# Routing in parts of four tiles, the choice for the last fifteen tiles in attention's first iteration, and a new order of all engines

## The chip, the cores and the metric

The kernel runs on one core of one Trainium2 chip. The metric is the device time of one execution in microseconds, and the time before is the median of three runs. Times of the trace are microseconds from the start of its span.

## The reference, cut to what matters

The input x has 8 sequences of 512 tokens with 256 features, so 4096 tokens. Two layers with a residual follow one another.

- The attention layer normalises x, makes queries, keys and values for 16 heads of 16 features, and attends only among the first 16 rows of each sequence, in up to three iterations in which the query of the next is the query plus the output of the last (with a stop if two outputs are near). All other rows get only the output bias `ob`. Of 32 tiles of 128 tokens, one (tile 0: the first 16 rows of all 8 sequences) depends on the attention; the other 31 need only x + `ob`.
- The feed-forward layer normalises x again and computes router scores, `sigmoid(x @ router_weight.T)`, for 32 experts. With a bias added, the experts are taken in four groups of eight; a group's score is the sum of its two best, the two best groups stay, and in them the four best experts of the token are chosen. Their scores, normalised and times 2.5, weigh the four expert outputs `down(silu(gate(x)) * up(x))`. A shared expert of twice the width is added for every token.

```python
grp = sfc.reshape(T, N_GROUP, E // N_GROUP)
group_scores = lax.top_k(grp, 2)[0].sum(-1)
_, gidx = lax.top_k(group_scores, TOPK_GROUP)
...
tmp = jnp.where(smask > 0, sfc, 0.0)
_, topk_idx = lax.top_k(tmp, TOP_K)
```

## The kernel before, in words

The program has a first stage (to about 180 us), a loop over units, and an end that adds expert rows to x and stores it.

**Tiles and steps.** Tiles 1 to 31 are worked in order as steps n = 0 to 30, and tile 0, which comes out of the attention, is step 31.

**Items of the first stage.** The work of the first stage is cut into items, each a letter with a number. The tables `FILL_PE`, `FILL_ACT` and `FILL_DVE` say which items each engine (TensorE, ScalarE, VectorE) does, in that order, before each of 23 steps of the attention, and after the last one (entry 23). An engine is an in-order queue: an item that waits holds up all that is behind it. The order is written out by hand in these tables.

- T: ScalarE normalises a tile, TensorE turns it with two transposes. L: ScalarE copies the turned tile out of PSUM, TensorE makes the router's logits. B: ScalarE copies eight late tiles' logits. C: ScalarE's sigmoid over a routing part. Z: a table load for silu by itself.
- R: VectorE's pieces of one routing part (`chosen`, `slots_of`): six pieces choose the experts, TensorE counts ranks (X), and pieces 7 and 8 give the slot number of each token's row (`slot_i`). Behind piece 7 of one part stand the counts of the early table. Parts are `PARTS`: tiles 1 to 8, 9 to 16, 17 to 31, and tile 0.
- S: ScalarE stages a tile, four copies of its normalised rows with their ids, in `xg`, a ring of four tiles. POOL then issues four indirect DMAs, called moves here, of the 128 rows of a copy each, to `slots_dram`, sorted by expert. A staged place is free again when the move out of it has landed. Until step `NARROW` (24) the ring has four places, after it two, as the loop needs the others.
- G, U, D: gate, up and down products of the shared expert for four tiles and one half of its width (D: for two tiles). On ScalarE G is the silu and D the copy out of PSUM, on VectorE U is their product. A: VectorE adds the copied pair to x.
- N: bias, statistics and inverse roots of a group of tiles. P: masks of the attention's weights. K, V, Y: the early table, which says which expert and which rows the first 32 units have.

**The attention's steps.** Entry 0 stands ahead of the turn of its input, entries 1 to 3 ahead of projection, local weights, keys and values, entries 4 to 9, 10 to 15 and 16 to 20 ahead of the steps of the three iterations, 21 and 22 ahead of the output. ScalarE takes part with one copy (entry 5), the exponential (E) and another copy in each iteration.

**The loop.** A unit is 128 sorted rows of one expert: SP loads them, TensorE turns them, then gate and up, silu on ScalarE, product on VectorE, down, a copy, and POOL scatters 128 rows to `pairs_dram`. 137 units (`FIXED`) are always run. VectorE stages each unit's weights. Loads use eight places of `xg` in units 0 to 23, and sixteen after that. A load into a place of `xg` waits first for all moves out of it: units 0 to 7 for the last moves of ring places 0 and 1, unit 24 for the last ones of places 2 and 3. Unit 32 (`EARLY`) and later wait for tile 0's move. ScalarE stages some last tiles inside the loop, ahead of a unit's silu (`STAGE_IN_LOOP`). POOL issues some scatters between its last moves (`SOON`).

**Weights.** SP loads expert weights over the space of the turned tiles, as shared-expert items free it: the last ones wait for product U15 of TensorE and for add A11 of VectorE (`KEPT_IN_XNT`).

**POOL's roots.** Early inverse roots run on POOL, among constants that it makes (`inverse_root`, `ROOTS`); VectorE and TensorE wait for the number of constants (`N_CONSTS`).

## Time and profile before

| | |
|---|---|
| median of three runs | 442.29 us (439.11, 442.29, 444.08) |
| profiled execution, span | 441.1 us |
| TensorE busy | 363.4 us (82%) |
| VectorE busy | 303.3 us (69%) |
| POOL busy | 301.9 us (68%) |
| ScalarE busy | 238.5 us (54%) |
| chain that ended last | PE 63%, DVE 15%, DMA 9%, issue 4%, ACT 3%, POOL 3% |
| units run | 137 |

The profile gives the profiled execution by its span, from the first to the last instruction of the program; its own time with what lies around the span is not listed apart, and the median of the runs is 1.2 us above the span. Busy shares are averages over stages with different limits. The chain follows each step back to what released it. PE is TensorE, DVE VectorE, ACT ScalarE, SP the engine that issues most DMAs. L1192 is the gate and up product of a unit, L1205 its down product, L1016 and L1067 the shared expert's products, L756 a move, L766 a scatter, L841 a staging, L913 a unit's silu, L1179 the turn of a unit's rows.

### The profile page before, as it was taken

To read this page: it belongs to the slowest core of one execution; us is meant where nothing else is said; L and a number is where in the kernel's file an instruction comes from. 1 tells how busy PE (TensorE), PEld (TensorE's weight loads), DVE (VectorE), ACT (ScalarE), POOL (GpSimd) and SP (SyncE) were. 2 spreads that over 40 slices of the span, in tenths; PEclk is the share of its full clock that TensorE was granted. 3 is DMA by queue.
4 is the path that set the end of the run, shared out by engine and by line. 5 is a ranking of instruction groups with operands and counts; after the bars stand their busy time and mean duration, and the time that the engine had idled before them with its cause. 6 is when DMAs were issued, how large, how long until landed. Compare 5 with 4: busy or idle time off the path is not lost.

```text
span 441.1 us, 9457 instructions
## 1 busy us (share of the span) xinstructions
PE 363.4 (82%) x2368; PEld 295.4 (67%) x2368; DVE 303.3 (69%) x1097; ACT 238.5 (54%) x612; POOL 301.9 (68%) x438
## 2 busy tenths in 40 slices
PE   0468899999788898799959999999999999999200
PEld 0354666757346455588849899999989989998200
DVE  3669995963997965367524468885477847887847
ACT  1454693578564656557725566556555656655100
POOL 5511888677887887877878777777777776666300
PEclk9999996999999999999989999999999999999855
DMA  7990233432228968778965885652798898997796
GB/s 168 250 332 24 90 115 115 155 119 92 111 103 330 397 243 273 266 234 274 291 200 170 274 241 152 186 173 97 255 308 282 293 328 278 340 292 250 264 309 214
DMA packets 47033, 98.01 MB, mean 222 GB/s; under 512 B 8697, under 2 KB 30846, under 8 KB 45696
## 3 DMA queue, kind: packets, MB, share of 16 engines
q1 hardware_dynamic: 33968, 62.70, 45.9%
q0 software_dynamic: 12720, 34.62, 21.1%
q8 instruction: 23, 0.38, 0.4%
q14 instruction: 34, 0.28, 0.2%
q10 hardware_dynamic: 288, 0.03, 0.1%
HBM read 53.93 MB, written 44.57 MB: 223 GB/s over the span
## 4 chain that ended last, share of the span: by engine, by line
PE 63%; DVE 15%; DMA 9%; issue 4%; ACT 3%; POOL 3%; SPq 1%; POOLq 0%; DVEq 0%; ACTq 0%
PE two_banks L1192 24%; PE two_banks L1205 12%; PE two_banks L1016 7%; PE two_banks L1179 6%; PE two_banks L1067 5%; DMA loopb<-slots_dram 3%; PE two_banks L971 3%; DVE x_sb L1816 3%; DMA slots_dram<-loopb,slot_i 2%; PE two_banks L965 2%; DMA gu_w<-pairs_dram 1%; DMA pairs_dram<-routing,loopb 1%; POOL pairs_dram L766 1%; PE two_banks L1151 1%; DVE loopb L1599 1%
## 5 line engine op out<-in xcount | busy, mean ns | idle before, releaser
L756 POOL DMA_INDIRECT slots_dram<-loopb,slot_i x128 | 129.0, 1008 | 49.3 <-issue 25.4
L1192 PE MATMUL two_banks<-routing,staged_w 128*128 128x128 f32 x1096 | 145.8, 276 | 0.1
L1192 PEld LDWEIGHTS two_banks<-routing,staged_w 128*128 128x128 f32 x1096 | 134.1, 193 | 0.4 <-ACT routing L908 0.4
L1205 PE MATMUL two_banks<-dn_w,routing 128*128 x274 | 83.3, 386 | 1.5 <-DVE routing L1802 1.3
L1802 DVE TENSOR_TENSOR routing<-routing,two_banks 128x128 f32<-128x128 f32 x137 | 39.1, 286 | 65.6 <-ACT routing L913 59.2
L1842 DVE COPY staged_w<-gu_w 128x512 f32 x137 | 62.2, 455 | 15.7 <-issue 12.4
L913 ACT ACTIVATE routing<-two_banks 128x128 f32<-128x128 f32 x137 | 38.0, 277 | 57.6 <-PE two_banks L1192 57.5
L1016 PE MATMUL two_banks<-gu_w,sgu_w 128*128 128x512 f32 (+1 forms) x128 | 63.1, 624 | 3.1 <-DVE loopb L1599 2.3
L1179 PE MATMUL two_banks<-ident,loopb 128*128 128x128 f32 x274 | 52.9, 275 | 10.3 <-DMA loopb<-slots_dram 8.9
L908 ACT ACTIVATE routing<-two_banks 128x256 f32<-128x256 f32 x137 | 52.0, 380 | 13.3 <-PE two_banks L1179 13.3
L766 POOL DMA_INDIRECT pairs_dram<-routing,loopb x44 | 45.7, 1038 | 17.4 <-issue 15.3
L1179 PEld LDWEIGHTS two_banks<-ident,loopb 128*128 128x128 f32 x274 | 38.0, 142 | 26.0 <-DMA loopb<-slots_dram 10.7
L1205 PEld LDWEIGHTS two_banks<-dn_w,routing 128*128 128x128 f32 x274 | 41.8, 193 | 3.4 <-issue 3.0
L766 POOL DMA_INDIRECT pairs_dram<-routing,stats x33 | 35.0, 1059 | 9.7 <-issue 7.3
L841 ACT ACTIVATE loopb<-x_sb,shift,rstd 128x1024 f32<-128x1024 f32 x32 | 39.5, 1234 | 2.8 <-DMA slots_dram<-loopb,slot_i 2.7
L1016 PEld LDWEIGHTS two_banks<-gu_w,sgu_w 128*128 128x128 f32 x128 | 24.0, 203 | 25.2 <-issue 18.4
L923 ACT ACTIVATE routing<-two_banks 128x256 f32<-128x256 f32 x77 | 29.6, 384 | 13.9 <-PE two_banks L1205 13.9
L965 PE MATMUL two_banks<-ident,gu_w 128*128 128x128 f32 x62 | 14.8, 337 | 22.2 <-POOL gu_w L736 15.9
L1067 PE MATMUL two_banks<-sdn_w,loopb 128*128 128x256 f32 x124 | 30.2, 386 | 3.2 <-ACT gu_w L880 1.3
L965 PEld LDWEIGHTS two_banks<-ident,gu_w 128*128 128x128 f32 x62 | 9.8, 183 | 28.5 <-POOL gu_w L736 15.8
L1067 PEld LDWEIGHTS two_banks<-sdn_w,loopb 128*128 128x128 f32 x124 | 22.6, 190 | 8.5 <-issue 3.5
L766 POOL DMA_INDIRECT pairs_dram<-sgu_w,loopb x20 | 20.0, 999 | 8.2 <-issue 7.5
(302 smaller groups left out, 514.6 us busy)
## 6 DMA issues: line engine op xcount, KB each, us to landing
loopb<-slots_dram SPq DMA_DIRECT2D x137, 128.5 KB, 2.8
routing<-pairs_dram SPq DMA_DIRECT2D x14, 512.0 KB, 5.3
loopb<-pairs_dram SPq DMA_DIRECT2D x10, 512.0 KB, 4.4
slots_dram<-blank SPq DMA_DIRECT2D x33, 136.0 KB, 27.1
gu_w<-in_gate_up SPq DMA_DIRECT2D x2, 2048.0 KB, 10.7
gu_w<-pairs_dram SPq DMA_DIRECT2D x8, 512.0 KB, 7.8
gu_w<-in_gate_up SPq DMA_DIRECT2D x6, 512.0 KB
x_sb<-in_x SPq DMA_DIRECT2D x2, 1024.0 KB, 13.9
```

The source lines that it names most:

```text
L756: pool.indirect_dma_start(out=slots_dram, out_offset=bass.IndirectOffsetOnAxis(ap=slot_i[:, at:at + 1], axis=0), in_=xg[:, r, :] if n < TT ...
L766: pool.indirect_dma_start(out=pairs_dram, out_offset=bass.IndirectOffsetOnAxis(ap=(kept_ids[:, u:u + 1] if u < KEPT else xg[:, place_of(u) ...
L841: act.activation(rows_of[:, :, 0:D], x_sb[:, t, :].unsqueeze(1).to_broadcast([P, TOPK, D]), ACT.Identity, bias=shift[:, t:t + 1], scale=rs ...
L908: act.activation(xT[:, u % 2], turn_ps[u % 2], ACT.Copy).then_inc(xT_ready, 1)
L913: act.activation(silu[:, u % 2, 0:I], bank[2 + u % 2][:, 0:I], ACT.Silu).then_inc(silu_done, 1)
L1016: ins = pe.matmul(o[:, 0:n], weights[:, m, c, :], xnT[:, 4 * q:4 * q + n // P, c, :], start=(c == 0), stop=(c == KC - 1))
L1067: ins = pe.matmul(pair_y_ps[:, i, :], pair_hid[:, m, t:t + P], sdn_w[:, m, :], start=(m == 0), stop=(m == 1))
L1179: ins = pe.transpose(turn_ps[u % 2][:, c, :], xg[:, place_of(u), c * P:(c + 1) * P], ident[:, :])
L1192: ins = pe.matmul(bank[2 + u % 2][:, m * P:(m + 1) * P], staged_w[:, u % 2, c, m * I:(m + 1) * I], xT[:, u % 2, c, :], start=(c == 0), sto ...
L1205: ins = pe.matmul(y_ps(u), hid[:, u % 2, 0:P], w, start=True, stop=True)
L1802: dve.tensor_tensor(hid[:, u % 2, 0:I], silu[:, u % 2, 0:I], bank[2 + u % 2][:, I:2 * I], ALU.mult).then_inc(hid_ready, 1)
L1842: dve.tensor_copy(staged_w[:, u % 2].rearrange("p c i -> p (c i)"), gu_w[:, bass.ds(ids[first][u % EIDS], 1)].rearrange("p a c i -> p (a c ...
```

## The change

The first routing part is cut in two: tiles 1 to 4 and 5 to 8. With that come a third array of resets, new PSUM places for logits and ranks, and waits for the third part where two parts had the second. POOL makes 25 constants, then the root of tiles 1 to 4, then the masks, the root of tiles 5 to 8 and the rest; the root of tiles 9 to 16 moves to VectorE. VectorE adds the bias of the next group of tiles before it makes the last group's shift. The turns of late tiles use two PSUM banks. The ring has four places until step 25. The shared down weights are loaded ahead of the attention's weights. The three tables are written anew: S25 to S27 stand ahead of the loop, and S28 to S31 at units 0, 3, 6 and 9; the choice for tiles 17 to 31 (R3 now) stands in entries 4 to 9.

```diff
@@ -48,12 +48,13 @@
 CAP_TILES = CAP // P
 USED_MOST = (PAIRS + E * (P - 1)) // P
 GROUPS_OF_TILES = [(1, 5), (5, 9), (9, 17), (17, 25), (25, 32)]
-PARTS = [(1, 9), (9, 17), (17, 32)]
+PARTS = [(1, 5), (5, 9), (9, 17), (17, 32)]
 HALVES = [(0, 16), (16, 32)]
 OUT_GROUPS = [(1, 9), (9, 17), (17, 21), (21, 25), (0, 1), (25, 28), (28, 30), (30, 32)]
 LOADS = TT - 24
...
-N_CONSTS = 34
+N_CONSTS = 36
+N_FIRST_CONSTS = 25
@@ -66,7 +67,7 @@
-NARROW = 24
+NARROW = 26
...
@@ -132,12 +133,12 @@
-assert STAGES[:2] == [PARTS[0][1] - 1, PARTS[1][1] - 1] and STAGES[3] == BEFORE_END and DONE_BY[3] < FIXED
+assert STAGES[:2] == [PARTS[1][1] - 1, PARTS[2][1] - 1] and STAGES[3] == BEFORE_END and DONE_BY[3] < FIXED
-STAGE_IN_LOOP = {0: 25, 2: 26, 5: 27, 8: 28, 11: 29, 15: 30, 18: 31}
+STAGE_IN_LOOP = {0: 28, 3: 29, 6: 30, 9: 31}
@@ -146,7 +147,7 @@
-ROOTS = [1, 1, *GROUPS_OF_TILES[0:3]]
+ROOTS = [1, 1, *GROUPS_OF_TILES[0:2]]
...
@@ -154,84 +155,86 @@
-    "T0 L0 T1 T2 T3 T4 L1 T5 L2 T6 L3 L4 T7 L5 L6 L7 T8 G0 X0 T9 T10 U0 L8 L9",
-    "T11 G1 T12 T13 T14 L10 U1 T15 L11 L12 L13 L14 L15 D0 T16 T17 G2 T18 U2",
-    "D1 T19 G3 T20 T21 L16 L17 T22 L18",
-    "T23 U3 L19 G4 L20 D2 L21 L22 X1 L23",
-    "D3 U4 T24",
-    "T25 G5 T26",
-    "U5 G6 T27 D4 T28",
-    "U6 L24 L25 L26 D5",
-    "T29",
-    "L27 T30",
-    "G7",
-    "L28 L29 L30 U7",
+    "T0 T1 L0 T2 L1 T3 L2 L3 T4 T5 L4 T6 L5 T7 L6 L7 X0 G0 U0 T8 T9 L8 T10 L9 T11 L10 G1 T12 L11 X1 T13 L12 U1 "
+    "T14 L13 T15 L14 L15 D0 G2 U2 D1 G3 U3 X2 G4",
+    "D2 T16 T17 D3",
+    "L16 L17 T18 T19 U4 L18 L19",
+    "T20 T21 G5 L20 L21 T22 T23 U5 L22 L23 T24 T25 L24 L25",
+    "T26 T27 G6 L26 L27",
+    "T28 T29 D4 L28 L29 T30 D5 L30 U6 G7 U7 G8",
-    "G8 U8 D6 D7 G9 X2 U9 G10",
+    "D6 D7 U8",
+    "G9",
+    "X3 U9",
+    "D8 D9 G10 U10",
-    "D8",
-    "D9",
-    "U10",
+    "G11",
+    "U11",
+    "D10 D11 G12 U12",
-    "G11 G12 U11",
-    "",
-    "Y0 D10",
-    "U12",
-    "D11 G13 U13 G14 T31 D12 L31 U14 D13 G15 U15 D14 D15",
+    "G13",
+    "U13",
+    "G14",
+    "U14",
+    "G15",
+    "Y0 D12 D13",
+    "U15",
+    "T31 D14 L31 D15",
-    "T0",
-    "L0 T1",
-    "T2 L1 T3 L2 T4 L3 T5 T6 L4 T7 L5 L6 L7 C0 S0 S1 T8 T9 T10 T11 L8 G0 L9 T12 T13 L10 L11 S2 L12 T14 L13 S3 T15 "
-    "L14 G1 L15 T16 T17 L16 T18 L17 Z0 C1 G2 L18 D0 T19 S4 T20 T21 T22 L19 D1 S5 L20 Z1 L21 L22 T23 G3 L23 T24 "
-    "S6 D2 S7 S8 Z2 B0 T25 T26 G4 L24 D3 L25 T27 G5 L26 T28 S9 L27",
-    "S10 T29",
-    "D4 T30 L28 E0",
-    "L29",
-    "D5 S11 G6 L30",
-    "S12 G7 S13 B1 C2",
-    "S14 G8 D6 D7 S15",
-    "S16 G9 E1",
-    "S17 G10",
-    "D8",
-    "S18",
-    "S19 G11",
-    "D9 E2",
-    "S20 G12 D10",
-    "S21 S22",
-    "D11 G13 T31 G14 L31 D12 S23 C3 Z3 D13 G15 S24 D14",
-    "D15",
+    "T0 T1 L0 T2 L1 T3 L2 L3 T4 C0 T5 L4 T6 L5 T7 L6 L7 C1 S0 S1 S2 S3 G0 T8 T9 L8 T10 L9 T11 L10 T12 L11 G1 T13 "
+    "L12 S4 T14 L13 T15 L14 L15 C2 S5 D0 G2 S6 D1 G3 S7 G4 S8 T16 T17 D2 L16 L17 T18 T19 D3 L18 L19 S9 T20 T21 L20 "
+    "L21 T22 T23 S10 L22 L23 T24 T25 B0 G5 L24 L25 T26 T27 S11 L26 L27 G6 T28 T29 S12 D4 L28 L29 T30 D5 L30 B1 C3 "
+    "G7 S13 S14",
+    "G8",
+    "D6 E0",
+    "D7 S15 S16",
+    "G9 S17",
+    "D8 D9 G10 S18",
+    "S19",
+    "G11",
+    "E1",
+    "D10 D11 G12 S20",
+    "S21",
+    "G13 S22",
+    "",
+    "G14",
+    "E2",
+    "",
+    "D12 D13 S23 S24",
+    "G15 S25",
+    "T31 L31 D14 C4 Z0 D15 S26 S27",
-    "R0 R0 N6 R0 R0 R0 R0 P0 P1 P2 R0 R0 N0 U0 N1 N2 U1",
-    "N3 N4 N5 R1 R1 R1",
-    "R1 R1 R1 U2 U3",
-    "R1",
-    "U4 R1",
+    "R0 R0 R0 R0 R0 R0 P0 R0 R0 N1 N2 R1 R1 R1 U0 R1 R1 R1 P1 P2 R1 R1 U1 N3 R2 R2 R2 U2 R2 R2 R2 N4 U3 R2 R2 N5",
+    "N6",
+    "N7 U4 N8",
+    "R3 R3 U6 R3",
+    "R3 R3 U7",
+    "U8 R3",
+    "A1",
+    "R3 R3 U9 A2",
+    "A3 A4",
+    "U10",
+    "A5",
+    "U11",
+    "A6",
+    "U12",
+    "A7",
+    "U13",
+    "A8",
-    "",
-    "U6",
-    "A1",
-    "R2 R2 U7 R2",
-    "R2 R2 R2 U8",
-    "A2",
-    "R2 U9 R2 A3",
-    "A4",
-    "",
-    "",
-    "U10",
-    "A5 A6",
-    "K0 U11 A7",
-    "",
-    "V0 A8 U12",
-    "U13 A9 A10 A11 R3 R3 U14 R3 U15 R3 R3 R3",
+    "K0 A9",
+    "U14",
+    "V0 A10",
+    "U15 A11 R4 R4 R4 R4 R4 R4",
...
@@ -307,7 +310,8 @@
-        resets = [by_expert(2 * sum(spans), 0), by_expert(2 * sum(spans), 0), by_expert(2 * sum(spans) - spans[1], 2)]
+        resets = [by_expert(2 * sum(spans), 0), by_expert(2 * sum(spans), 0)] + [
+            by_expert(2 * sum(spans) - spans[1], k) for k in (2, 3)]
...
@@ -492,11 +496,11 @@
-        early_turn_ps = [bank[0 if n % 2 == 0 and n < LATE_TURNS else 7][:, 0:D].rearrange("p (c t) -> p c t", c=KC)
-                         for n in range(TT)]
-        logit_ps = [bank[4], bank[5]]
+        turn_banks = [0 if n % 2 == 0 and n < LATE_TURNS else 1 if n % 2 and LATE_TURNS < n < TT - 1 else 7 for n in range(TT)]
+        early_turn_ps = [bank[turn_banks[n]][:, 0:D].rearrange("p (c t) -> p c t", c=KC) for n in range(TT)]
+        logit_ps = [bank[4], bank[6], bank[5]]
-        rank_ps = [bank[1][:, 0:8 * E], bank[1][:, 8 * E:16 * E], bank[1][:, 0:15 * E], bank[5][:, D:D + E]]
+        rank_ps = [bank[1][:, 0:4 * E], bank[1][:, 4 * E:8 * E], bank[1][:, 8 * E:16 * E], bank[1][:, 0:15 * E], bank[5][:, D:D + E]]
...
@@ -536,8 +540,8 @@
+                    sp.dma_start(sdn_w[:, :, :], sh_down).then_inc(shared_w_in, 16)
-            sp.dma_start(sdn_w[:, :, :], sh_down).then_inc(shared_w_in, 16)
...
@@ -624,7 +628,7 @@
-            last = PARTS[1][1] - 2
+            last = PARTS[2][1] - 2
...
@@ -710,16 +714,6 @@
-            const(pool.memset(batch_mask[:, :, :], 0.0))
-            for g in range(4):
-                q = batch_mask[32 * g:32 * g + 32]
-                const(pool.affine_select(q[:, 0, :], q[:, 0, :], [[0, ROWS]], ALU.is_ge, MASKED, base=ROWS - 1,
-                                         channel_multiplier=-1))
-                const(pool.affine_select(q[:, 1, :], q[:, 1, :], [[0, ROWS]], ALU.is_ge, MASKED, base=-ROWS,
-                                         channel_multiplier=1))
-            const(pool.tensor_copy(ident_b[:, :], ident[:, :]))
-            const(pool.tensor_copy(vals.rearrange("p g (j n) -> p (g j) n", j=4)[:, :, 4 * HD:],
-                                   quad_mask[:, :].unsqueeze(1).to_broadcast([P, 16, 4])))
@@ -729,15 +723,25 @@
-            inverse_root(ROOTS[2])
+            for k in (0, 2, 3):
+                const(pool.memset(resets[k], 1.0))
+                const(pool.memset(resets[k][:, :, 0:1], 0.0))
-            for k in (0, 2):
-                const(pool.memset(resets[k], 1.0))
-                const(pool.memset(resets[k][:, :, 0:1], 0.0))
-            assert made[0] == N_CONSTS
-            for what in ROOTS[3:]:
-                inverse_root(what)
+            assert made[0] == N_FIRST_CONSTS
+            inverse_root(ROOTS[2])
+            const(pool.tensor_copy(ident_b[:, :], ident[:, :]))
+            const(pool.memset(batch_mask[:, :, :], 0.0))
+            for g in range(4):
+                q = batch_mask[32 * g:32 * g + 32]
+                const(pool.affine_select(q[:, 0, :], q[:, 0, :], [[0, ROWS]], ALU.is_ge, MASKED, base=ROWS - 1,
+                                         channel_multiplier=-1))
+                const(pool.affine_select(q[:, 1, :], q[:, 1, :], [[0, ROWS]], ALU.is_ge, MASKED, base=-ROWS,
+                                         channel_multiplier=1))
+            inverse_root(ROOTS[3])
+            const(pool.tensor_copy(vals.rearrange("p g (j n) -> p (g j) n", j=4)[:, :, 4 * HD:],
+                                   quad_mask[:, :].unsqueeze(1).to_broadcast([P, 16, 4])))
...
@@ -950,16 +954,17 @@
-            turned = [0]
+            turned = []
-                turned[0] = n + 1
+                if n == LATE_TURNS + 1:
+                    pe.wait_ge(slots_ready, 3)
+                elif n >= 2:
+                    pe.wait_ge(xnT_ready, [m for m in turned if turn_banks[m] == turn_banks[n]][-1] + 1)
-                    pe.wait_ge(xnT_ready, n)
-                elif n >= 2:
-                    pe.wait_ge(xnT_ready, n - 1)
+                turned.append(n)
...
@@ -974,7 +979,7 @@
-                    pe.wait_ge(xnT_ready, turned[0])
+                    pe.wait_ge(xnT_ready, [m for m in turned if turn_banks[m] == 7][-1] + 1)
...
@@ -993,12 +998,12 @@
-                    if part == 1:
+                    if part == 2:
-                    elif part:
+                    elif part == 3:
...
@@ -1092,7 +1097,7 @@
-            pe.wait_ge(scores_done, 2)
+            pe.wait_ge(scores_done, 3)
...
@@ -1542,13 +1547,12 @@
-                a, b = GROUPS_OF_TILES[3 + k // 3 % 2]
-                if k in (0, 3):
-                    add_bias(3 + k // 3)
-                elif k in (1, 4):
-                    moments(3 + k // 3)
-                elif k == 6:
-                    shifts(*GROUPS_OF_TILES[2])
+                g = 2 + k // 3
+                a, b = GROUPS_OF_TILES[g]
+                if k % 3 == 0:
+                    add_bias(g)
+                elif k % 3 == 1:
+                    moments(g)
...
@@ -1558,6 +1562,7 @@
+                    dve.wait_ge(consts_made, N_CONSTS)
...
@@ -1603,9 +1608,9 @@
-                        if (j, taken_of[j]) == (1, 7):
+                        if (j, taken_of[j]) == (2, 7):
-                        elif (j, taken_of[j]) == (2, 7):
+                        elif (j, taken_of[j]) == (3, 7):
...
@@ -1647,16 +1652,18 @@
+            add_bias(1)
-            statistics(1)
+            moments(1)
+            ask_root(*GROUPS_OF_TILES[1])
-            statistics(2)
+            add_bias(2)
-            dve.wait_ge(consts_made, N_CONSTS)
+            dve.wait_ge(consts_made, N_FIRST_CONSTS)
@@ -1848,8 +1855,8 @@
-                        next_of(3)
-                        next_of(3)
+                        next_of(4)
+                        next_of(4)
```

## Rows read from the trace of the kernel before

**Rows 1.** Chain of waits of the loop, in time: start, length (us), what.
```profile
220.24 0.89 PE two_banks L1192 x8
...
223.37 2.43 DMA slots_dram<-loopb,slot_i
...
229.29 1.71 PE two_banks L1192 x8
...
232.07 0.89 PE two_banks L1192 x8
...
236.71 0.89 PE two_banks L1192 x8
...
244.20 0.89 PE two_banks L1192 x8
```

**Rows 2.** Timeline of ScalarE: start, length (us), engine, line, operation, idle before.
```profile
110.20 1.28 ACT L818 ACT_TABLE_LOAD   x1
...
166.84 1.23 ACT L841 ACTIVATE loopb<-x_sb,shift,rstd 128x1024 f32<-128x1024 f32 x1
...
182.07 0.26 ACT L913 ACTIVATE routing<-two_banks 128x128 f32<-128x128 f32 x1
...
185.05 1.24 ACT L841 ACTIVATE loopb<-x_sb,shift,rstd 128x1024 f32<-128x1024 f32 x1 [0.86 <-DMA slots_dram<-loopb,slot_i]
```

**Rows 3.** Timeline of POOL: moves of rows, columns as before.
```profile
41.95 2.99 POOL L756 DMA_INDIRECT slots_dram<-loopb,slot_i  x1 [14.73 <-DVE slot_i L1392]
...
133.81 1.15 POOL L756 DMA_INDIRECT slots_dram<-loopb,slot_i  x1 [1.76 <-DVE slot_i L1392]
...
174.05 0.96 POOL L756 DMA_INDIRECT slots_dram<-loopb,slot_i  x1 [0.19 <-issue]
```

**Rows 4.** Timeline of VectorE: routing parts, statistics and attention, columns as before.
```profile
19.59 2.28 DVE L1281 TENSOR_TENSOR x_sb<-x_sb,row_sb 128x2048 f32<-128x2048 f32 x1
...
28.34 0.42 DVE L1318 TENSOR_TENSOR routing<-routing,row_sb 128x256 f32<-128x256 f32 x1 [2.70 <-ACT routing L818]
...
37.04 0.16 DVE L1565 TENSOR_REDUCE staged_w<-local_sb 128x2 f32<-128x32 f32 x1
...
39.47 0.41 DVE L1385 TENSOR_TENSOR routing<-two_banks,first_slot 128x256 f32<-128x256 f32 x1
...
41.55 2.28 DVE L1281 TENSOR_TENSOR x_sb<-x_sb,row_sb 128x2048 f32<-128x2048 f32 x1
...
51.23 0.68 DVE L1662 COPY routing<-two_banks 128x512 f32<-128x512 f32 x1
...
88.81 0.41 DVE L1731 TENSOR_TENSOR routing<-two_banks,row_sb 128x256 f32<-128x256 f32 x1
...
112.78 0.66 DVE L1318 TENSOR_TENSOR routing<-routing,row_sb 128x480 f32<-128x480 f32 x1
...
118.81 0.19 DVE L1355 TENSOR_SCALAR small<-small 128x60 f32<-128x60 f32 x1
...
124.72 1.23 DVE L1375 TENSOR_TENSOR_SCAN gu_w<-gu_w 128x512 bf16<-128x512 bf16 x1
...
129.09 0.65 DVE L1385 TENSOR_TENSOR routing<-two_banks,first_slot 128x480 f32<-128x480 f32 x1
```

**Rows 5.** Busy time by stretch: window, length, each engine's busy us (instructions), granted clock, DMA.
```profile
51.20:88.80 37.60, 35.02 (x160) 24.75 (x161) 30.76 (x132) 21.85 (x45) 29.66 (x54) 0.91 0.36 127
88.80:159.80 71.00, 63.54 (x362) 38.86 (x361) 52.11 (x206) 46.57 (x79) 57.75 (x103) 1.00 0.53 205
```

**Rows 6.** Timeline of TensorE: shared expert's down product and the next operation.
```profile
83.27 1.89 PE L1067 MATMUL two_banks<-sdn_w,loopb 128*128 128x256 f32 x8
85.00 1.88 PE L1016 MATMUL two_banks<-gu_w,sgu_w 128*128 128x512 f32 x4
```

**Rows 7.** Busy time by stretch, with the clock granted to TensorE, columns as in rows 5.
```profile
66.00:68.00 2.00, 1.33 (x10) 1.09 (x10) 1.86 (x22) 0.58 (x3) 1.62 (x5) 0.97 0.21 81
68.00:70.00 2.00, 1.93 (x9) 1.93 (x10) 1.93 (x9) 0.50 (x2) 2.00 (x4) 0.50 0.35 128
```

3 lines of the change are left out of this document (2 added, 1 removed).

## The prediction, made before the changed kernel was run

> **What bounds the kernel now.** I read the chain of waits first, in order of time. From about 180 us to the end of the expert loop it is one line, TensorE's gate and up matmuls of one unit after another: units 24 and 27 stand at 232.07 and 236.71, so a unit costs 1.547 us [rows 1]. 137 units at that pace are fixed work that the change does not touch. What can move is when unit 0 starts and what interrupts the pace. The same rows show two interruptions: 220.24 to 229.29 holds two units and 5.96 us of waiting, 229.29 to 232.07 another 1.2, 236.71 to 244.20 (four units) 1.3, and in front of them stand POOL's moves of rows to slots_dram, whose landing takes 2.43. The loop's load of unit 24 needs tile step 30's move, that of unit 32 needs step 31's. So POOL's moves are the second bound. ScalarE adds one: its staging at 185.05 waited 0.86 for a move to land [rows 2].
>
> Next I read POOL's timeline [rows 3]. Its first move starts at 41.95 after 14.73 idle, because slot numbers of the first part were late. It then runs almost without rest, but at 133.81 it is released by slot numbers again, those of the last fifteen tiles. From there to 174.05 it issues 31 moves further, 1.30 each: 5.2 us per tile, four moves. Everything POOL does for steps 16 to 31 hangs on 133.8 (called Q below), not on 41.95. Between the two it needs 83 us for 16 tiles and has 92.
>
> **What the change does to Q.** VectorE makes the slot numbers, so I add up its queue. Terms [rows 4]: choosing eight tiles 8.7 (28.34 to 37.04), preparing attention's weights 2.4 (to 39.47), their slots 2.1 (to 41.55), then bias, two U products and statistics of eight tiles 9.7 (to 51.23, attention's first copy): 2.3 for the bias in the row, 0.6 each U, so 6.1 for the statistics. Choosing fifteen tiles is 12.5: 6.0 with one U from 112.78 to 118.81, then to the end of the scan at 125.95, less that U. Eight to fifteen is 0.54 per tile, so four tiles cost 6.5; bounds are half of eight tiles and all of them, 4.4 and 8.7. Their slots are 1.35 (half of 2.1 to all of it).
>
> *Up to attention's copy.* The new step 0 holds three parts, two groups' statistics and four U. It starts at about 18.6 where the row has 19.59: POOL makes the first two roots before the masks now, an estimate that I bound by 0 and 2 us. Sum: 2.3 bias + 7.85 + 2.4 + 6.1 + 7.85 + 2.4 (four U) + 8.4 (next group) + 12.2 (eight tiles, slots, early counts) = 49.5, so 68.1, and 69 with a 1 us wait for U1. Before it was 51.2. The first slot numbers come at 18.6 + 2.3 + 6.5 + 1.3 + 1.35 = 30.1, so POOL starts 12 us earlier. That costs nothing and gains nothing by itself: POOL has spare time before Q.
>
> *Up to the first iteration.* In the stretch from 51.2 to 88.8 VectorE was busy 30.8 [rows 5]; less the second part's 12.2 and its U's, some 18 are attention's own and the last group's statistics. With U4, U5 and A0 that is 20 now. I add 5 for waits on TensorE (its projection stands behind T16, T17, D3; T16 waits for the shift made last in step 0, and T17 now for the third part's slot numbers, made just before it). So keys and values are there at about 94.6. Here is the new wait. R3 stands ahead of iteration 0 on VectorE and needs sigmoid C3, and C3 needs L30, which TensorE has in step 5, behind the keys: matmul 0.7, D4 and D5 at 1.73 each (83.27 to 85.00) [rows 6], ScalarE's copies between them 2.2, T28 to L30 some 2.3, a table load of 1.28 [rows 2] and the sigmoid 0.6: about 10. VectorE idles meanwhile, and everything of the attention is queued behind it. R3 starts at 105; three pieces with U6 are 6.0; iteration 0 begins at 111. Before, it was 88.81 [rows 4].
>
> *Up to Q.* Now by the pieces of the first iteration as it ran before. Query and head roots 4.3 (115.4); two more pieces and U7 5.8 (121.2), and TensorE's D6 waits for that U7, having run dry at about 114; scaling 2.0 (123.3); D6, D7 with a copy between and U8 (127.0); transposes, copy and value matmuls (130.7); rank X3 1.9; slots 3.8 (129.09 to 133.5, less a U) [rows 4]: **Q is 136.4**, later than 133.8. All that the first part gained is lost there. With no wait but that for C3 Q would be 127; these are my two ends, and I take the later, as its waits follow from the order of the queues.
>
> **From Q to the loop.** Five edits matter together. The moves' ring keeps four places up to step 25 (NARROW 26); S25 to S27 go ahead of the loop; S28 now stands at unit 0, before its gate, and waits for step 26 to land. S23 stands in step 21, behind D13. TensorE's work from Q to D13 is 14 whole items of 1.72, three narrow ones of 1.35, the table's turn and two iterations of some 4 us each: 37 us with no gap, S23 done at 175.5. I follow the queues: D8 waits for U9 (137), D9, G10, U10 delay iteration 1 to 145; its value matmuls stand behind D10, D11, G12, U12 (163); iteration 2 ends at 179; Y0, D12 and D13 end at 183; S23, 1.35 with its ids (1.23 in the row of 166.84) [rows 2], at 185. In the stretch from 88.8 on TensorE was busy 63.5 of 71 [rows 5]; here it would be 37 of 47, hence less dense. POOL has done step 22 at Q + 7 x 5.2 = 172.8 and starves 12 us. Steps 23 to 26 take 20.8, landing 2.4, S28 1.35: the first gate at **209.5**. Before it was at 182.07 [rows 2]: 27.4 later. SP's loads of weights 26 to 31 also wait longer (for A11, now behind U15), but end before that; SP's first row loads need steps 24 and 25, and are inside it too.
>
> What comes back: with moves done before units 24 and 32 the 5.96, 1.2 and 1.3, about 1.0 of staging, and up to 2.8 in small stalls at later units, when POOL's scatters are less behind: 12.3 at most, 9.5 at least. The rest goes together: order of the biases, a third array of resets, banks of turns, sh_down ahead of attention's weights in SP's queue, which are used after 69. VectorE's 49.5 us hide it, and without that cover it would cost 0 to 2 us. Sum: 441.1 + 27.4 - 12.3 = 456.2 for the span; the median of the runs shown lies 1.2 above this execution's span, and I keep that: **457 us**.
>
> **Clock.** From 66 to 68 TensorE was busy 1.33 of 2 us, and from 68 to 70 it was granted 0.50, the 1.2 GHz level [rows 7]. It kept work of some 7 us at half speed, a loss of about 3.4. The new order lets TensorE stand for longer: about 6 us ahead of D6, and pieces while VectorE waits for C3. The Trainium skill (TensorE: Matmul & The Clock Gate, Part 1) says that idling halves this clock and that sustained work brings it back; the row agrees. By it the sum would be larger; I count none in 457, since in those places TensorE often waits for VectorE anyway.
>
> **Rivals.**
> 1. Dense TensorE from Q on: Q 136.4, S23 at 175.5, gate at 200, +17.9 - 12.3: 448. For it, TensorE's 90% before; against it, four D's that each wait for ScalarE. Chance 0.17.
> 2. No wait but C3's: Q 127, S23 at 167, gate 191.6: +9.5 - 12.3, so 439.5. Chance 0.13.
> 3. Faster: POOL is never starved and Q falls. Gate = Q + 11 x 5.2 + 2.4 + 1.35 = Q + 61. It decides at Q = 129, with S23 by 165: gate 190, 1% gained. At Q = 125: gate 186, 434 us. For it: slot numbers have been POOL's largest wait. Against it: the C3 chain. Chance 0.12.
> 4. Two more half-speed stretches of 3.4 on the path: 464. The two intervals of no work named above are the places. Chance 0.08. The rule of the Trainium skill (TensorE: Matmul & The Clock Gate, Part 1) would bring this about.
> 5. The first part gains nothing (its sigmoid is late): POOL starts near 41 as now. Q stays where it was forecast, so 457 again; counted with the forecast.
>
> Forecast with 5: 0.5. A measurement of this kernel, whose three runs differ by 1.1%, tells about 1% from no change. Faster by over 1%: rival 3 and a third of rival 2, 0.16. Within: the rest of 2 and a bit of 1, 0.12. Slower: 0.72. The range, 439 to 467, leaves out rival 3, half of rival 2 and some of the top, about 0.2 in all; its lower end is rival 2's, its upper the forecast with 9.5 for 12.3, rival 4 and rounding.
>
> **What would show it.** First move near 30; VectorE's first attention copy near 69; an idle VectorE of about 10 us released by the sigmoid ahead of R3; POOL idle ahead of step 13 (waiting for S13, behind G7), ahead of step 16 until about 136, and ahead of step 23; ScalarE's staging at unit 0 released by a move; no gap at units 22 to 32. If slots of the last fifteen tiles come before 129, or S23 before 166, the forecast is wrong; likewise if the gate of unit 0 comes before 191 or the stalls at units 22 to 32 remain.

## The result, and the profile after

The changed kernel takes **471.74 us** (median of four runs, 470.76 to 472.76) against 442.78 for the kernel before (four runs, 439.11 to 444.08): a ratio of 1.0681, 95% interval 1.0619 to 1.0742. It is slower, as forecast, but by 29 us and not by 15: 457 was too low, and 471.74 lies above the range. The profiled execution has a span of 469.0 us and took 470.76. Its lines have moved by a few: L1197 is the gate and up product (L1192 before), L760 a move, L845 a staging, L917 a unit's silu, L1604 a U on VectorE, L1072 a D on TensorE, L1669 attention's first copy, L1738 the first operation of an iteration, L1397 slot numbers.

VectorE's timeline, columns as in [rows 4]:

```profile
48.73 0.69 DVE L1604 TENSOR_TENSOR loopb<-loopb,two_banks 128x512 f32<-128x512 f32 x1 [1.74 <-PE two_banks L1021]
...
57.66 0.69 DVE L1604 TENSOR_TENSOR loopb<-loopb,two_banks 128x512 f32<-128x512 f32 x1 [1.61 <-PE two_banks L1072]
...
72.63 0.69 DVE L1669 COPY routing<-two_banks 128x512 f32<-128x512 f32 x1
...
80.91 0.35 DVE L1672 TENSOR_SCALAR routing<-two_banks,col_sb 128x128 f32<-128x128 f32 x1 [5.67 <-PE two_banks L1105]
...
111.13 0.66 DVE L1323 TENSOR_TENSOR routing<-routing,row_sb 128x480 f32<-128x480 f32 x1 [11.23 <-ACT routing L822]
...
117.17 0.42 DVE L1738 TENSOR_TENSOR routing<-two_banks,row_sb 128x256 f32<-128x256 f32 x1
...
137.73 0.69 DVE L1604 TENSOR_TENSOR loopb<-loopb,two_banks 128x512 f32<-128x512 f32 x1 [8.39 <-PE two_banks L1021]
...
146.85 0.22 DVE L1397 TENSOR_SCALAR slot_i<-top 128x60 int32<-128x60 f32 x1
```

Attention's copy, at 51.23 before [rows 4], comes at 72.63. VectorE then idles 5.67 us for the projection, 11.23 us for sigmoid C3 ahead of the choice, 8.39 us for U8's product. Iteration 0 begins at 117.17 (88.81 before), and the slot numbers of the last fifteen tiles are written at 146.85.

TensorE's timeline of two places ahead of which it stood, 3.87 and 5.04 us, and its stretches with the granted clock (columns as in [rows 6] and [rows 5]):

```profile
73.41 0.93 PE L970 MATMUL two_banks<-ident,gu_w 128*128 128x128 f32 x4 [3.87 <-ACT gu_w L813]
74.47 3.62 PE L1072 MATMUL two_banks<-sdn_w,loopb 128*128 128x256 f32 x8
77.89 2.91 PE L1105 MATMUL two_banks<-routing,dn_w 128*128 128x128 f32 x24
...
127.35 3.78 PE L1072 MATMUL two_banks<-sdn_w,loopb 128*128 128x256 f32 x8 [5.04 <-DVE loopb L1604]
131.91 3.75 PE L1072 MATMUL two_banks<-sdn_w,loopb 128*128 128x256 f32 x8 [0.78 <-ACT gu_w L884]
```

```profile
72.00:76.00 4.00, 2.40 (x8) 1.69 (x9) 3.14 (x6) 3.09 (x7) 3.62 (x5) 0.83 0.28 104
...
128.00:132.00 4.00, 3.22 (x9) 2.09 (x7) 1.30 (x2) 0.82 (x2) 0.96 (x2) 0.50 0.19 70
132.00:136.00 4.00, 4.00 (x9) 3.07 (x10) 0.00 (x0) 3.27 (x5) 0.00 (x0) 0.50 0.00 0
```

The same eight products took 1.89 us in the kernel before [rows 6]. Here D3, D6 and D7 take 3.62, 3.78 and 3.75, and from 128 to 136 the granted clock is 0.50.

TensorE stood in other places too: 2.82 us ahead of G7 and G8 at 115.12 (clock 0.63 from 116 to 120), and 4.34 us ahead of tile 0's turn T31. The clock then fell for the last products of the first stage and the first units of the loop. First the changed kernel, then the stretch of the kernel before in which its loop starts:

```profile
203.30 0.44 PE L970 MATMUL two_banks<-ident,staged_w 128*128 128x128 f32 x2 [4.34 <-ACT staged_w L808]
```

```profile
204.00:228.00 24.00, 16.25 (x62) 13.15 (x61) 8.75 (x47) 11.66 (x24) 21.01 (x38) 0.58 0.66 217
```

```profile
180.00:192.00 12.00, 11.02 (x85) 9.85 (x84) 5.90 (x28) 7.22 (x21) 9.67 (x19) 1.00 0.64 212
```

POOL's timeline, the moves ahead of which it idled, and ScalarE's, the stagings of steps 23 and 28 and the first gate:

```profile
31.55 1.23 POOL L760 DMA_INDIRECT slots_dram<-loopb,slot_i  x1 [12.55 <-ACT loopb L847]
...
119.04 0.96 POOL L760 DMA_INDIRECT slots_dram<-loopb,slot_i  x1 [12.21 <-ACT loopb L847]
...
141.20 0.96 POOL L760 DMA_INDIRECT slots_dram<-loopb,slot_i  x1 [12.23 <-ACT loopb L847]
...
147.35 0.96 POOL L760 DMA_INDIRECT slots_dram<-loopb,slot_i  x1 [1.28 <-DVE slot_i L1397]
...
174.32 0.96 POOL L760 DMA_INDIRECT slots_dram<-loopb,slot_i  x1 [6.26 <-ACT loopb L847]
...
198.44 0.96 POOL L760 DMA_INDIRECT slots_dram<-loopb,slot_i  x1 [8.98 <-ACT loopb L847]
```

```profile
196.33 1.23 ACT L845 ACTIVATE loopb<-x_sb,shift,rstd 128x1024 f32<-128x1024 f32 x1
...
220.15 1.24 ACT L845 ACTIVATE loopb<-x_sb,shift,rstd 128x1024 f32<-128x1024 f32 x1 [5.73 <-DMA slots_dram<-loopb,slot_i]
...
221.39 0.25 ACT L917 ACTIVATE routing<-two_banks 128x128 f32<-128x128 f32 x1
```

POOL starts 10 us earlier than before [rows 3] and then starves four times, for ScalarE's stagings of steps 13, 15, 20 and 23. The first gate (ScalarE's silu of unit 0) is at 221.39 (182.07 before [rows 2]), 39.3 later. The gate and up products of the first and of the last unit, in the kernel before and in the changed one:

```profile
180.65 1.16 PE L1192 MATMUL two_banks<-routing,staged_w 128*128 128x128 f32 x8
...
408.97 1.05 PE L1192 MATMUL two_banks<-routing,staged_w 128*128 128x128 f32 x8
```

```profile
214.76 2.05 PE L1197 MATMUL two_banks<-routing,staged_w 128*128 128x128 f32 x8 [0.76 <-ACT routing L912]
...
438.06 1.05 PE L1197 MATMUL two_banks<-routing,staged_w 128*128 128x128 f32 x8
```

So 29.1 us, the whole difference, are there when the loop ends. Counted from the first gate the loop gave back 10.2, counted from the first unit's products 5.0, as the gate's wait for S28 lies between the two. The gaps at units 22 to 32 [rows 1] are gone.

One execution of the first run under 5 (465.60 us) was in a slower state, 1.6% above the fastest of its kernel, and is left out of its median below.

### The profile page after: what moved, and what is told of

Its sections match the earlier page's. It is cut to its first block, busy times and chain, and to the rows that moved or that the text cites. A ratio compares the mean times of both kernels' runs of the same rounds, so it can differ in the third digit from the quotient of the medians.

```text
span 469.0 us, 9500 instructions
## 1 busy us (share of the span) xinstructions
PE 375.4 (80%) x2370; PEld 303.6 (65%) x2370; DVE 310.3 (66%) x1139; ACT 239.3 (51%) x610; POOL 297.1 (63%) x439
## 4 chain that ended last, share of the span: by engine, by line
PE 45%; DMA 3%; DVE 3%; issue 2%; POOL 1%; ACT 0%; POOLq 0%; SPq 0%; DVEq 0%; ACTq 0%
PE two_banks L1197 25%; PE two_banks L1210 12%; PE two_banks L1184 6%; DVE x_sb L1823 3%; DMA pairs_dram<-routing,loopb 1%; DMA gu_w<-pairs_dram 1%; POOL pairs_dram L770 1%; DMA slots_dram<-loopb,slot_i 1%; PE two_banks L1030 0%; PE two_banks L1080 0%; PE two_banks L1037 0%; POOLq L784 0%; DVEq L286 0%; ACT sdn_w L927 0%; SPq L627 0%
## 5 line engine op out<-in xcount | busy, mean ns | idle before, releaser
L760 POOL DMA_INDIRECT slots_dram<-loopb,slot_i x128 | 127.6, 997 | 82.7 <-ACT loopb L847 59.6
L1197 PE MATMUL two_banks<-routing,staged_w 128*128 128x128 f32 x1096 | 147.8, 279 | 0.8 <-ACT routing L912 0.8
L1197 PEld LDWEIGHTS two_banks<-routing,staged_w 128*128 128x128 f32 x1096 | 136.3, 195 | 1.2 <-ACT routing L912 1.1
L1849 DVE COPY staged_w<-gu_w 128x512 f32 x137 | 63.0, 461 | 11.0 <-issue 10.9
L1021 PE MATMUL two_banks<-gu_w,sgu_w 128*128 128x512 f32 (+1 forms) x128 | 65.1, 644 | 5.7 <-DVE loopb L1604 5.7
L917 ACT ACTIVATE routing<-two_banks 128x128 f32<-128x128 f32 x137 | 37.9, 277 | 60.2 <-PE two_banks L1197 59.8
L770 POOL DMA_INDIRECT pairs_dram<-routing,loopb x44 | 44.7, 1015 | 21.0 <-issue 20.4
L1072 PE MATMUL two_banks<-sdn_w,loopb 128*128 128x256 f32 x124 | 37.5, 455 | 10.9 <-DVE loopb L1604 7.6
L1021 PEld LDWEIGHTS two_banks<-gu_w,sgu_w 128*128 128x128 f32 x128 | 25.3, 211 | 29.6 <-issue 19.7
L845 ACT ACTIVATE loopb<-x_sb,shift,rstd 128x1024 f32<-128x1024 f32 x32 | 39.4, 1232 | 5.7 <-DMA slots_dram<-loopb,slot_i 5.7
L1072 PEld LDWEIGHTS two_banks<-sdn_w,loopb 128*128 128x128 f32 x124 | 26.7, 226 | 18.3 <-DVE loopb L1604 8.3
L813 ACT ACTIVATE gu_w<-x_sb,shift,rstd 128x256 f32<-128x256 f32 x31 | 17.5, 594 | 18.7 <-DVE shift L1279 11.5
```

Of the source, the lines that this page charges most:

```text
L760: pool.indirect_dma_start(out=slots_dram, out_offset=bass.IndirectOffsetOnAxis(ap=slot_i[:, at:at + 1], axis=0), in_=xg[:, r, :] if n < TT ...
L770: pool.indirect_dma_start(out=pairs_dram, out_offset=bass.IndirectOffsetOnAxis(ap=(kept_ids[:, u:u + 1] if u < KEPT else xg[:, place_of(u) ...
L845: act.activation(rows_of[:, :, 0:D], x_sb[:, t, :].unsqueeze(1).to_broadcast([P, TOPK, D]), ACT.Identity, bias=shift[:, t:t + 1], scale=rs ...
L917: act.activation(silu[:, u % 2, 0:I], bank[2 + u % 2][:, 0:I], ACT.Silu).then_inc(silu_done, 1)
L1021: ins = pe.matmul(o[:, 0:n], weights[:, m, c, :], xnT[:, 4 * q:4 * q + n // P, c, :], start=(c == 0), stop=(c == KC - 1))
L1072: ins = pe.matmul(pair_y_ps[:, i, :], pair_hid[:, m, t:t + P], sdn_w[:, m, :], start=(m == 0), stop=(m == 1))
```

## The experiments

Medians below are of 4 runs, of 3 for the first run under 5, of 10 for three variants of the kernel before and of 6 for run 4. Each set spreads over 2 to 7 us, so a difference under about 2 us is not told apart by the times; where the profile of the run tells it, that is said. "Stalls" are the time from the first unit's products to the last one's, less 136 times 1.546 us, a unit's pace in both kernels where nothing stalls: 18.1 before, 13.0 after.

**1. The choice behind iteration 0's query** (VectorE's entries 4 to 7).

```diff
-    "R3 R3 U6 R3", "", "R3 R3 U7", "U8 R3",
+    "U6", "", "R3 R3 R3 U7", "R3 R3 U8 R3",
```

> VectorE's first pieces of the choice of the last fifteen tiles (R3, which wait for sigmoid C3) are put two places later, behind iteration 0's query and behind its probabilities, in place of ahead of both; the number of pieces is the same. Theory: C3's wait stood ahead of everything of the attention; now VectorE does the query in it, so the probabilities come some 6 us earlier, the last fifteen tiles' slot numbers at about 141 in place of 147.1, POOL's step 16 with them, and the time falls by 4 to 6 us, to 466 to 468. Rival: the choice and its wait are needed before the slot numbers anyway, so what iteration 0 gains the choice gives back: slot numbers stay at 146 to 148, time within 2 us.

Measured: 464.95 us (ratio to the kernel before 1.0537, 1.0466 to 1.0609), 6.8 less. VectorE's timeline:

```profile
110.92 0.42 DVE L1738 TENSOR_TENSOR routing<-two_banks,row_sb 128x256 f32<-128x256 f32 x1
...
138.80 0.22 DVE L1397 TENSOR_SCALAR slot_i<-top 128x60 int32<-128x60 f32 x1
```

The query comes 6.2 us earlier, the slot numbers 8.1, the first gate 6.6 (214.81). The place of the choice, in front of everything of the attention, cost about 7 us; part of that is D7, which came back to full speed here (1.96 us for 3.75), while D6 stayed at 3.78.

**2. TensorE kept busy.** Forty transposes of the identity ahead of D6; then, in a second run, 32 more ahead of T16.

```diff
+    if j == 6:
+        for _ in range(40):
+            pe.transpose(bank[7][:, 0:P], ident[:, :], ident[:, :])
     pe.wait_ge(pair_hid_ready, 2 * q + 2)
second run, besides
+    if j == 16:
+        pe.wait_ge(xnT_ready, 16)
+        for _ in range(32):
+            pe.transpose(bank[7][:, 0:P], ident[:, :], ident[:, :])
     turn(j)
```

> Forty 128x128 transposes of the identity matrix, into a bank that nobody reads, stand on TensorE ahead of the wait of D6 for U7; the result is unchanged. Theory: in the changed kernel TensorE stood for 5.04 us ahead of D6, and D6 and D7 then ran at a granted 0.50 (3.78 and 3.75 us for what takes 1.73 elsewhere); with the interval filled they take about 1.75 each, so U8, the probabilities behind it and the slot numbers come 3 to 4 us earlier: time 467 to 469. Rival: these products lie beside VectorE's and ScalarE's work, so even at full speed the slot numbers stay at 146 to 147 and the time within 1 us; or the transposes last past 126.6 us and the time rises by as much.

> As the run with forty transposes ahead of D6, and 32 more ahead of the turn T16 in step 1, where TensorE of the changed kernel stood for 3.87 us and D3 then took 3.62 in place of 1.89 us. Theory: half speed cost time in both places; D3 takes 1.9 and the projection starts 1.5 to 2 us sooner, so attention and the logits up to C3 come 2 us earlier and the time falls by 2 more: 466.5 to 468.5. Rival: what the projection gains is lost in the wait for C3, whose chain of turns, logits and ScalarE's copies sets iteration 0: the time stays at 469 to 471; or the transposes themselves last past the end of the wait and the time rises.

Measured: 469.63 (1.0656, 1.0595 to 1.0716) and 466.56 (1.0527, 1.0444 to 1.0609), 2.1 and 5.2 less. TensorE's timeline of the second, and one of its stretches:

```profile
74.10 1.97 PE L1079 MATMUL two_banks<-sdn_w,loopb 128*128 128x256 f32 x8
75.90 2.84 PE L1112 MATMUL two_banks<-routing,dn_w 128*128 128x128 f32 x24
...
125.29 1.99 PE L1079 MATMUL two_banks<-sdn_w,loopb 128*128 128x256 f32 x8 [0.52 <-DVE loopb L1611]
128.06 1.97 PE L1079 MATMUL two_banks<-sdn_w,loopb 128*128 128x256 f32 x8 [0.78 <-ACT gu_w L884]
```

```profile
128.00:132.00 4.00, 3.94 (x16) 2.76 (x17) 0.17 (x1) 3.42 (x5) 0.00 (x0) 1.00 0.00 0
```

D3, D6 and D7 (L1079 here) take 1.97 to 1.99, the clock is 1.00, and work that does nothing made the kernel faster. The slot numbers come at 143.25 and 140.95 in place of 146.85, the first gate at 217.68 and 215.38: in these two places half speed cost 6.0 us up to the gate. The pause ahead of T31 was not filled, and the clock is 0.50 again from 206 to 218 in the second run.

**3. Step 23 staged earlier.**

```diff
-    "G14", "E2", "", "D12 D13 S23 S24", "G15 S25", "T31 L31 D14 C4 Z0 D15 S26 S27",
+    "S23 G14", "E2", "S24 S25", "D12 D13", "G15 S26", "T31 L31 D14 C4 Z0 D15 S27",
```

> ScalarE stages tile step 23 ahead of D13 and steps 24 to 27 as much earlier; nothing else moves. Theory: the first gate of the loop is set by S28, S28 by the move of step 26, and that by the move of step 23, which in the changed kernel starts at 198.4 us although POOL ended step 22 at 189.6, because S23 stood behind D13 on ScalarE (196.3). With S23 early, POOL goes on at about 190 and the gate comes 7 to 9 us sooner: 221.4 to about 213.5, time 471.7 to 463 to 465. Rival: the start of the loop is set by the attention's end, the weights behind A11 or the first row loads, and S28 only lies beside them: the gate stays at 219 to 221, time within 2 us.

Measured: 468.13 (1.059, 1.0539 to 1.064), 3.6 less and not 7 to 9. POOL's move, TensorE and ScalarE at the start of the loop:

```profile
190.68 0.96 POOL L760 DMA_INDIRECT slots_dram<-loopb,slot_i  x1 [0.19 <-issue]
```

```profile
216.57 2.05 PE L1197 MATMUL two_banks<-routing,staged_w 128*128 128x128 f32 x8 [3.63 <-issue]
```

```profile
215.00 1.24 ACT L845 ACTIVATE loopb<-x_sb,shift,rstd 128x1024 f32<-128x1024 f32 x1 [0.87 <-DMA slots_dram<-loopb,slot_i]
...
218.66 0.28 ACT L917 ACTIVATE routing<-two_banks 128x128 f32<-128x128 f32 x1 [2.31 <-PE two_banks L1197]
```

POOL goes on without a rest and S28 waits only 0.87, but the gate now waits for unit 0's products, which stood 3.63 us. The profile names no releaser for that, but VectorE's timeline, and TensorE's a little earlier, show one:

```profile
210.62 0.19 DVE L1323 TENSOR_TENSOR routing<-routing,row_sb 128x32 f32<-128x32 f32 x1 [5.85 <-ACT routing L822]
...
216.04 0.77 DVE L1849 COPY staged_w<-gu_w 128x512 f32 x2 [0.74 <-issue]
```

```profile
204.82 3.62 PE L1072 MATMUL two_banks<-sdn_w,loopb 128*128 128x256 f32 x8
```

The products read weights that VectorE copies, and start 0.53 us behind that copy, as in the changed kernel (214.23 and 214.76). The copy stands behind tile 0's choice, which waited 5.85 us for its sigmoid C4, and that stands behind D14, here at half speed (3.62). Two paths end within 3 us of each other; shortening one gains the distance to the other.

**4. No staging ahead of unit 0.**

```diff
-STAGE_IN_LOOP = {0: 28, 3: 29, 6: 30, 9: 31}
+STAGE_IN_LOOP = {3: 28, 6: 29, 9: 30, 12: 31}
```

> The stagings of steps 28 to 31 stand at units 3, 6, 9 and 12 of the loop in place of 0, 3, 6 and 9, so that no staging stands ahead of the gate of unit 0. Theory: that gate waits for S28, which waits 5.73 us for the move of step 26 to land; without it the gate comes 3 to 5 us earlier (216.5 to 218.5), and the moves of steps 28 to 31 are late by less than what they have to spare before units 24 and 32: time 467 to 469. Rival: the start is then bound by what stands just behind, the row loads of units 0 and 1 and their turns (unit 0's rows landed for a turn that had waited to 212.6, unit 1's turn waited 4.97 us beyond its pace): the time stays within 2 us, and stalls of a few us come at units 1 to 3 or 24 in place of the gate's.

Measured: 472.31 (1.0717, 1.0665 to 1.0768), no gain. In its profile the gate stands at 216.80, 4.6 sooner, and the stalls are 9.7; that execution was the fastest of its six, so the profile does not settle how much of this is kept.

**5. The edits together.** Runs 1 and 3 with the first transposes, and then with both groups.

> Three edits of earlier runs together: S23 to S27 staged earlier, the choice of the last fifteen tiles behind iteration 0's query, and the forty transposes ahead of D6. Alone they gave 3.6, 6.8 and 2.1 us against 471.7. Theory: the choice and the clock act on the attention and the slot numbers, S23 on the moves from there to the gate; they lie one behind the other, so they add up: 471.7 - 12.5 = 459, the first gate at about 208. Rival: each of them ends at the next of several paths that lie within 3 us of each other (with S23 early the gate of unit 0 waited for the attention's end and for weights at 218.7, not for a move), so together they give what the largest gave, 464 to 466.

> All edits that helped, together: steps 23 to 27 staged earlier (alone 3.6 us), the choice of the last fifteen tiles behind iteration 0's query (6.8), the transposes ahead of D6 and of T16 (5.2). Theory: these are separate causes on one path, so they add up: 471.7 - 15.6 = 456, and what is left over the kernel before, about 14 us, is the later start of attention (copy at 72.6 in place of 51.2 us) less the stalls saved. Rival: with the start of the loop bound by the attention's end and its weights, the three only replace one another: 459 to 461, as the three edits without the second group of transposes gave 460.

Measured: 459.44 (1.0352, 1.0249 to 1.0454) and 458.61 (1.036, 1.0268 to 1.0451). The first is what the sum gave (459). The second lies between the theory (456) and the rival (459 to 461), nearer to the rival; the times do not tell the two runs apart, though the gate comes 3.0 sooner in the second. ScalarE of the second:

```profile
206.93 0.28 ACT L917 ACTIVATE routing<-two_banks 128x128 f32<-128x128 f32 x1 [1.29 <-PE two_banks L1204]
```

The gate is now 14.5 us sooner than in the changed kernel and still 24.9 later than before; the stalls are 10.7. The gate waits for unit 0's products, and these (204.85) follow VectorE's copy of their weights (204.32), the second path of run 3. Together the edits bring 13.1 of the 29 us.

**6. POOL's first moves held back** until the second part's slot numbers.

```diff
-pool.wait_ge(slots_ready, 1 + [a <= t < b for a, b in PARTS].index(True))
+pool.wait_ge(slots_ready, max(2, 1 + [a <= t < b for a, b in PARTS].index(True)))
```

> POOL's first moves wait until the slot numbers of tiles 5 to 8 are there as well, so POOL starts near 47 in place of 31.5 us; nothing else differs from the changed kernel. Theory: the 10 us by which the four-tile part lets POOL start sooner than before buy nothing, as POOL stands for 12 us ahead of step 13 and for 12 ahead of step 15 anyway: time within 1.5 us of 471.7. Rival: POOL's queue is the bound and these 15 us come through to the moves of steps 16 to 26: time up by 8 to 15 us.

Measured: 485.0 (1.0947, 1.0856 to 1.1039), 13.3 more, with POOL's first move at 46.95. The theory fell. ScalarE and VectorE:

```profile
55.56 1.24 ACT L845 ACTIVATE loopb<-x_sb,shift,rstd 128x1024 f32<-128x1024 f32 x1 [10.41 <-DMA slots_dram<-loopb,slot_i]
```

```profile
84.31 0.68 DVE L1669 COPY routing<-two_banks 128x512 f32<-128x512 f32 x1
```

The rival had the size, but not the way: it is not POOL's queue that passes the delay on, but ScalarE's. S4 needs the place of step 0, stands among the turns and logits of step 0 and waits 10.41 us for that move; sigmoid C2, the third part's choice and attention's copy (84.31) are behind it. So in this order the early first part is needed.

**7. The third part's choice behind attention's copy.** R2 and what hangs on it moved to entries 1 to 3 of VectorE, TensorE's products and turns with them; VectorE's list, cut:

```diff
-    "... R1 R1 U1 N3 R2 R2 R2 U2 R2 R2 R2 N4 U3 R2 R2 N5", "N6", "N7 U4 N8", "U5 A0", "R3 R3 U6 R3", "", "R3 R3 U7", "U8 R3",
+    "... R1 R1 U1", "N3 U2 N4", "R2 R2 R2 R2 R2 R2", "N5 U3 R2 R2 N6 U4 N7", "N8 U5 A0 U6", "", "R3 R3 R3 U7", "R3 R3 U8 R3",
```

> The changed kernel with the choice of tiles 9 to 16 (R2, with N3 to N5, U2, U3) taken out of VectorE's step 0 and put behind attention's first copy and its projection, TensorE's and ScalarE's items that hang on it moved along, and the choice of the last fifteen tiles behind iteration 0's query as in the run before; the four parts stay. Theory: what costs most in the change is not the four-tile part, nor any one wait, but that VectorE does three parts ahead of attention (copy at 72.6 in place of 51.2 us) while it idles later (5.7 us ahead of the projection, 11 us ahead of C3); with R2 behind the copy, the copy comes at 53 to 56, keys and values at 86 to 93, the first gate at 203 to 211, time 453 to 461. Rival: VectorE has the same work ahead of the slot numbers of the last fifteen tiles in whatever order, or TensorE's turns and logits set when C3 comes, so it is only moved: sigmoid C3 stays near 110 and the time lands where the choice behind the query alone brought it, 463 to 467.

Measured: 476.25 (1.0765, 1.0668 to 1.0861), slower than the change. VectorE:

```profile
51.29 0.69 DVE L1669 COPY routing<-two_banks 128x512 f32<-128x512 f32 x1 [1.65 <-PE two_banks L1095]
...
122.05 0.69 DVE L1604 TENSOR_TENSOR loopb<-loopb,two_banks 128x512 f32<-128x512 f32 x1 [16.43 <-PE two_banks L1021]
```

The copy is back at 51.29, but U3 and G4 now stood behind the choice and its rank, T16 came at 86.7 in place of 73.4, C3 at 121.9, and U6 ahead of the query waited 16.43. An early copy alone gains nothing where the logits come later. This order was bad in its own way, and the run does not decide the theory.

**8. Products later in VectorE's first step.**

```diff
-    ... R1 R1 U1 N3 R2 R2 R2 U2 R2 R2 R2 N4 U3 R2 R2 N5
+    ... R1 R1 N3 R2 U1 R2 R2 R2 R2 U2 R2 N4 R2 R2 N5 U3
```

> In VectorE's step 0 the products U1, U2 and U3 of the changed kernel stand a few pieces of the choice later, so that TensorE has their up products when VectorE comes to them (U1 and U2 waited 1.74 and 1.61 us). Theory: VectorE's step 0 sets attention's start one for one, so the copy comes 2 to 3.3 us sooner, at 69.3 to 70.6, and the time falls by 2 to 3 us, to 468.5 to 470. Rival: TensorE is now held up by the later U1 and U2 (D0 and the gate products behind them), or the turn T16 waits for shifts that are no sooner, so the projection ends at 80.8 as before and the time stays within 1 us.

Measured: 474.04 (1.074, 1.0658 to 1.0821), 2.3 more; copy at 74.52. TensorE:

```profile
52.50 3.78 PE L1072 MATMUL two_banks<-sdn_w,loopb 128*128 128x256 f32 x8 [2.85 <-DVE loopb L1604]
```

TensorE stood 2.85 us for U1, worked on at half speed, and VectorE waited for it all the same. The waits for U1 and U2 are a loop between the two engines, and where they stand in one list does not remove them. That the copy's 1.9 us came through as 2.3 agrees with one for one, within the spread.

**9. Four parts in the order of before.** The lists, ring and stagings of the kernel before, with the new part put in; in a second run its rank stands sooner on TensorE, and the next statistics behind its slot numbers.

```diff
-    "R0 R0 N6 R0 R0 R0 R0 P0 P1 P2 R0 R0 N0 U0 N1 N2 U1", "N3 N4 N5 R1 R1 R1", ...
+    "R0 R0 R0 R0 R0 R0 N1 N2 R0 R0 R1 R1 R1 R1 P0 R1 R1 P1 P2 R1 R1 N3 U0 N4 N5 U1", "N6 N7 N8 R2 R2 R2", ...
second run
-    T8 G0 X0 T9 T10 U0 X1 L8 L9
+    X0 T8 G0 T9 T10 U0 X1 L8 L9
```

> One half of the change by itself: four parts (tiles 1 to 4 and 5 to 8 chosen separately) with the order of TensorE, ScalarE, VectorE, the narrow ring and the stagings of the loop as before; the new part's choice stands behind the first part's in VectorE's step 0. Theory: the order costs the time, not the split. The split adds about 4.9 us to VectorE ahead of attention (two choices of 6.5 for one of 8.7, two slot steps of 1.35 for one of 2.1), so attention's copy comes near 56, the first move near 30 and the first gate 3 to 6 us later than 182: time 445 to 449, with the stalls at units 22 to 32 as before. Rival: the split costs the greater part, since two groups' statistics and a second set of slot numbers hold up VectorE and everything behind it: 460 or more. Second rival: POOL's earlier start comes through to the moves and the time falls below 440.

> As the run of four parts in the old order, with TensorE's rank of the first part ahead of turn T8 and product G0, and the next group's statistics behind the first slot numbers, so that VectorE does not stand 5.1 us for that rank. Theory: attention's copy is then at about 57 in place of 62.1, and what follows keeps its distance (first gate 131 us behind the copy, in the kernel before and in that run alike), so the first gate comes at about 188 and the time is 449 to 451; what is left over the kernel before is the split's own work on VectorE. Rival: the gate is bound by POOL or by TensorE's turns and logits, not by the copy, and the time stays at 454 to 456.

Measured: 454.92 (1.0274, 1.019 to 1.0358) and 450.13 (1.0184, 1.0107 to 1.0262). The first was above the 445 to 449 expected, since VectorE stood 5.10 us for the new rank. VectorE and ScalarE of the second:

```profile
57.08 0.68 DVE L1665 COPY routing<-two_banks 128x512 f32<-128x512 f32 x1
```

```profile
190.73 0.26 ACT L915 ACTIVATE routing<-two_banks 128x128 f32<-128x128 f32 x1
```

Copies at 51.2 (the kernel before), 57.1 and 62.1 come with gates at 182.1, 190.7 and 193.5, and times of 442.6, 450.1 and 454.9: in this order the time follows attention's copy nearly one for one (7.5 for 5.9, 4.8 for 5.0), the gate less evenly. In the better of the two the split costs 7.5 us, with the change's smaller edits that stay in it (POOL's order, the added resets, the order of loads and biases); the new order, with its ring and stagings, costs the other 21.6.

**10. The kernel before with the other end of the change, with its scatters behind its moves, and with TensorE kept busy.**

```diff
-NARROW = 24
+NARROW = 26
-STAGE_IN_LOOP = {0: 25, 2: 26, 5: 27, 8: 28, 11: 29, 15: 30, 18: 31}
+STAGE_IN_LOOP = {0: 28, 3: 29, 6: 30, 9: 31}
-    "D15",
+    "D15 S25 S26 S27",
second kernel
-SOON = {TT - 3: 4, TT - 2: 9, TT - 1: 14}
+SOON = {TT - 1: 8}
third kernel
+    if (kind, j) in (("T", 20), ("T", 21), ("L", 16), ("L", 17), ("T", 22), ("L", 18)):
+        for _ in range(5):
+            pe.transpose(bank[1][:, D:D + P], ident[:, :], ident[:, :])
```

> The other end of the change by itself, on the kernel before: the moves' ring keeps four places to step 25, steps 25 to 27 are staged ahead of the loop, steps 28 to 31 at units 0, 3, 6 and 9. Theory: the stalls at units 22 to 32 shrink by 9 to 12 us, as in the changed kernel, but the gate of unit 0 waits for the staging of step 28 and so for the move of step 26, which landed at 195.1 in the kernel before: the gate goes from 182 to about 197, net 445 to 449. Rival: the moves come sooner when their stagings do, so that step 26 lands before 190 and the gate loses less than the stalls give back: 434 to 440, faster than before.

> The kernel before, with the early scatters of the loop, which stand between POOL's moves of steps 29, 30 and 31, put behind the moves of steps 29 and 30 (8 of them ahead of step 31, in place of 4, 9 and 14 in front of three steps). Theory: TensorE's 7.2 us of waiting at units 22 to 24 of the kernel before are for step 30's move, and that stood behind scatters; with them behind, the stall shrinks by 3 to 5 us and the time falls to 437 to 440. Rival: scatters that come late hold the places of the outputs, so units 25 to 30 wait instead, and the time stays within 1 us or rises.

> The kernel before with five transposes of the identity matrix ahead of each of six turns and logits of its step 2, where TensorE worked 1.33 of 2 us and the granted clock then fell to 0.50 for some 7 us. Theory: with the pauses filled the clock stays at 1.00 there, product U3 takes 1.88 in place of 3.62, and keys, values and all that follows come 2 to 3.4 us sooner: 439 to 440.5. Rival: that stretch lies beside VectorE, which was busy nearly throughout 56 to 68 and waits for TensorE only later, or the transposes delay the turns by what they save: 441 to 444.

Measured: 443.63 (1.0044, 1.0007 to 1.0081), 443.43 (1.0011, 0.9974 to 1.0048), 443.17 (1.0016, 0.9974 to 1.0058): none differs from before by 1%. In the second and third the rival had said so; the first lies between its theory (445 to 449) and its rival (434 to 440). ScalarE of the first, TensorE of the second, and a stretch and TensorE of the third:

```profile
191.69 1.24 ACT L841 ACTIVATE loopb<-x_sb,shift,rstd 128x1024 f32<-128x1024 f32 x1 [7.97 <-DMA slots_dram<-loopb,slot_i]
```

```profile
317.27 0.69 PE L1179 MATMUL two_banks<-ident,loopb 128*128 128x128 f32 x2 [3.00 <-DMA loopb<-slots_dram]
```

```profile
68.00:72.00 4.00, 4.00 (x31) 3.48 (x31) 2.26 (x9) 2.00 (x5) 3.62 (x7) 1.00 0.33 122
```

```profile
228.32 0.69 PE L1182 MATMUL two_banks<-ident,loopb 128*128 128x128 f32 x2 [6.73 <-DMA loopb<-slots_dram]
```

Each removed what it was to remove, and the time came back elsewhere. The gap at units 22 to 24 is gone in the first, and S28 waits 7.97 at unit 0 for step 26's move, so that the first gate comes at 192.94 in place of 182.07; it is gone in the second, and units 77 to 80 wait for rows, by 9.6 us over their pace. In the third the clock is 1.00 where it was 0.50 [rows 7] and unit 0 starts 1.5 us sooner, and the turn of unit 24 waits 6.73 for step 30's move. The stalls are 17.9, 20.5 and 19.9, against 18.1. That POOL's queue of moves and scatters bounds all three is what these waits point to; a kernel with less work on POOL was not tried.

## Why the forecast was wrong, point by point

By the forecast's own stations, in us:

| station | forecast | changed kernel | with TensorE kept busy twice |
|---|---|---|---|
| first move | 30 | 31.55 | 31.05 |
| attention's copy | 69 | 72.63 | 72.26 |
| iteration 0 begins | 111 | 117.17 | 115.1 |
| slot numbers of the last fifteen tiles | 136.4 | 146.85 | 140.95 |
| first gate | 209.5 | 221.39 | 215.38 |
| time | 457 | 471.74 | 466.56 |

- **The line of waits was the one forecast; its size, and two of its claims, were not.** VectorE's full first step, the wait for C3 ahead of iteration 0 (11.23; forecast about 10), Q later than before, POOL starved ahead of step 23 and S28 waiting for a move all stand in the rows. The choice behind the query, which takes that wait out of attention's way, gave 6.8 back.
- **The step that failed with the largest term is the clock: "I count none in 457, since in those places TensorE often waits for VectorE anyway".** TensorE stood 5.04 us ahead of D6, and D6 and D7 then took 3.78 and 3.75; U8, the exponentials and the rank were behind them, and VectorE idled 8.39 for U8. Ahead of the projection it was the same with D3. Filling both places took 5.2 off the time and 6.0 off the gate, where the forecast had put nothing. The Trainium skill (TensorE: Matmul & The Clock Gate, Part 1) says that idling halves this clock; by that rule these losses were due in both places, and the granted 0.50 agrees. Rival 4 named the mechanism and a price (two stretches of 3.4), but as a case of its own with chance 0.08: it came on top of the forecast. That its 6.8 is near the 6.0 is in part luck. Of its two places D6 came; while VectorE waited for C3 the granted clock stayed at 1.00 (100 to 112), and the other loss was at D3, which it did not name. What half speed cost behind the pauses of 2.82 and 4.34 us, no run shows.
- **The term "69 with a 1 us wait for U1" was mis-sized**: the waits for U1, U2 and the rank were 1.74, 1.61 and 0.61, and the copy came 3.6 later. (The forecast's 69, 20 and 5 make 94.0 where it goes on with 94.6, which changes none of this.) Moving the products in the list did not take these waits away (8), so what they cost by themselves is not shown; read off the stations, those 3.6 and the 6.0 of half speed are 9.6 of the gate's 11.9. Some 2.3 are not assigned; G7 and G8 at a lowered clock lie in that stretch.
- **"Costs nothing and gains nothing by itself" was wrong of the first part's early start.** Holding it back cost 13.3 (6). POOL had the spare time that was read, but ScalarE had not: its staging of step 4 waits for step 0's place, in front of logits. Rival 5, by which a late first part costs nothing, falls with it as far as one run at 46.95 can tell (the rival had 41): the time went up.
- **The stalls given back** were 10.2 behind the first gate, inside 9.5 to 12.3 and below the 12.3 that the sum took. Ring and stagings alone bring most of that, but no time: put on the kernel before (10) they gave back 8.4 behind a gate that came 10.9 later, so the wait only moved from units 22 to 24 to the gate. What the rows suggest for the changed kernel, and no run takes apart, is that a gate 39 us later finds POOL further on with its moves.
- **S23 at 185 was 196.33**, with POOL starved 8.98 as against 12. But the line from S23 to the gate is not the only one: without its delay the time fell only 3.6, for then unit 0's products waited for weights that VectorE copies behind tile 0's choice, a path that the forecast did not have.
- **The signs.** POOL's waits ahead of steps 13 and 23 came; the one put ahead of step 16 stood ahead of step 15, for ScalarE's staging behind D7, and a fourth, ahead of step 20, was not foreseen. The loop shows no gap at units 22 to 32, as forecast.

Of the 29.1 us between 442.6 and 471.7, the runs assign 7.5 to the split with the smaller edits (450.1 with the old order) and 13.1 to half speed in two places, the place of the choice and the late staging (458.6 without them). The last 8.5, from 450.1 to 458.6, hold attention's start at 72 in place of 57 and the half speed at the start of the loop (clock 0.64 from 196 to 212 in that run), less the stalls that a late loop spares; no run took that apart.

## What to carry to other kernels

Where an edit makes TensorE stand, count the work behind the pause at the lower clock unless a row shows that somebody else ends later; a pause filled with idle transposes tells in one run. Before calling an earlier start worthless because the next engine has spare time, look whose in-order queue holds a buffer that this start frees. And when a gap in a loop closes, look for it at other units: three edits of the kernel before each removed a wait, and none changed the time.

## What the runs showed of the hardware that was not expected

After 2.85, 3.87, 4.19 and 5.04 us of standing, eight 128x256 products took 3.78, 3.62, 3.78 and 3.78 us in place of 1.89 to 1.99 (the 2.85 is from run 8, ahead of D0, the 4.19 from run 1, ahead of D6). After 2.55 us ahead of D8 they took 1.99, at a granted 1.00. Transposes that nobody reads kept the granted clock at 1.00 in all three places where they were tried, two in the changed kernel and one in the kernel before: five of them, some 0.7 us, at each of six places in a row of short pauses did it there, where the clock had been 0.50. A clock back at full speed bought 5.2 us in one kernel and nothing measurable in the other, where the turn of a later unit then waited the longer (6.73 us for a move).
